# State-space stage: gate and sums of y done by VectorE inside the y bank, and part of the products taken from states kept in the B bank

## The chip, the cores and the metric

The kernel runs on one core of a Trainium2 chip. The metric is the device time of one execution in microseconds (us); the time before is the median of three runs. One further execution was profiled.

## The reference, cut to what matters

The program is a chain of layers. The first is a state-space block of 12 layers over a tensor of 8 images x 1024 tokens x 64 channels; the others (convolution, attention, graph, slices, experts) are not touched. One layer computes, for each image:

```
xn = layernorm(x);  xp = xn @ pw + pb;  z = silu(xp)
for xf, in the order of time forward and backward:
    u     = softplus(xp @ cw + cb)
    delta = softplus((u @ w_delta) @ dtw + dtb);  B, C = u @ w_B, u @ w_C      # 16 states
    h_t   = exp(delta_t * A) * h_(t-1) + delta_t * B_t * u_t                    # per channel, per state
    y_t   = sum over states of h_t * C_t;      out = y + u * D
x = out_forward * z + out_backward * z + x
```

## The kernel before

Two images lie on the 128 partitions (channel by image), 1024 tokens (L) in the free dimension. A *turn* is one layer of one such pair: 12 layers x 4 pairs = 48 turns. In a turn there are 32 *units*, k = 0 to 31: units 0 to 15 are the forward direction, 16 to 31 the backward one, eight to each half (512 tokens) of the sequence. A unit holds four states of one image, spread with the channels over the partitions, in two slices of 512 columns. Couples c = k//2 hold two units.

Every engine runs its own written-out order over k, and semaphores tie them together:

- **TensorE** (`turn`, and `job` for the small products): at each k first `inputs(k+1)` (L304: B of the next unit into one of the two banks `B_ps`, once scan k-1 has read it). At even k `add_y(k/2 - 3)` (L313: four matmuls add two units' products into the one bank `y_ps`), at odd k `exponents` of couple (k//2 + 2) (L286 and L289: 16 matmuls into `ring`, once ScalarE has read the couple before). Then the job of the list `back`. Among these are `sk_0`, `sk_1` at k = 10, 11 (L335, L336: D * (u0 + u1) into the bank `pp`), and `comb0`, `comb1` at k = 6, 30 (L320 to L322: three identity matmuls sum g_fwd, g_bwd and skip into `pp`). All jobs share the one bank `pp`.
- **ScalarE**: at even k `decay(k+2)`, `decay(k+3)` (L428: dA = exp of ring), the jobs' readers (`skip` from `pp`, L469), and at k = 9 the table load for silu, z, and the load back.
- **VectorE**: `scan(k)` (L692: two scans of 512 columns from dA and `B_ps` into one of 8 buffers `h`). After scan k it does `output_aside(k-3)` (L700) for the six units in ASIDE = (3, 6, 15, 17, 20, 24): hC = h * C, 1024 columns. `scale_y` (L711) takes `y_ps` times dx out to SBUF at k = 12, 20, 28 and, for the last group, at k = 4 of the next turn. `gate` (L714) multiplies `pp` by z at k = 7 and 31.
- **GpSimd**: the other 26 products hC = h * C (L603) into 4 buffers (product k waits for the add_y of unit k-4), and eight elementwise operations of 1024 columns for this turn and the next, among them dx1 (L617, at k = 2, after the last scale_y of the turn before), q1 (k = 6) and `update` (L610, x += gz, k = 5).
- **SP** fetches the rows of C, broadcast over partitions, into `Cb`.

In short the names used below: "exponents(n)" is the group of 16 matmuls that TensorE issues at odd k for couple n, "decays(n, n+1)" ScalarE's reading of them.

Of the kernel before, what the change touches and what calls it, by code (L numbers as in the profile page):

```python
# [2 lines left out]
P = 128  # L3
# [55 lines left out]
def ssm_stage(nc, x_in, params, consts, selectors, c_rows, x_sb, t_sb):  # L59
# [15 lines left out]
    ASIDE = (3, 6, 15, 17, 20, 24)  # L75

    front = {1: "rest1_0", 3: "rest1_1", 22: "rest0_0", 24: "rest0_1"}
    back = {0: "BC1_0", 1: "low1_0", 2: "BC1_1", 3: "low1_1", 4: "xc_0", 5: "xc_1", 6: "comb0",
# [3 lines left out]
    everything = [jobs[k] for k in range(UNITS) for jobs in (front, back) if k in jobs]  # L82
    own_jobs = [n for n in everything if n[:2] in ("sk", "co") or n[:-2] in ("BC1", "rest1", "low1")]
# [3 lines left out]
    def serial(body, name, last=False):  # L87

        if isinstance(body, int) and body < 0:
            return opening.index(name) + 1  # L90
        i = (own_jobs if last else everything).index(name)
        missing = isinstance(body, int) and body == 0 and i < everything.index("comb0")
        return body * FULL + len(opening) + i + (1 if missing else 0)
# [6 lines left out]
    act_a = Ahead("rstd xn w_d cf_exp cf_ln cb_exp cb_ln dt0_exp dt0_ln lr0 dt1_exp dt1_ln rates")  # L100
    act_e = Ahead("lr1 z")
# [3 lines left out]
    def inside(t, k):  # L105

        return t * (UNITS - len(ASIDE)) + k + 1 - sum(m < k for m in ASIDE)

    def aside(t, k):

        return t * len(ASIDE) + 1 + sum(m < k for m in ASIDE)

    with ExitStack() as ctx:
# [6 lines left out]
        def some(name, shape, count=2):  # L120
# [6 lines left out]
        w_dt, w_d = sb("w_dt", [P, P]), sb("w_d", [P, P])  # L127
# [4 lines left out]
        z, gz, g_fwd, skip = (spare[:, i * L:(i + 1) * L] for i in range(4))  # L132
        g_bwd = sb("g_bwd", [P, HALF])
# [4 lines left out]
        digit = sb("digit", [PARTS, HALF], bf16)  # L138
        dA, hst, hC, Cb = (some(n, [P, L], count) for n, count in (("dA", DECAYS), ("h", STATES), ("hC", OUTS), ("Cb", ROWS)))
# [11 lines left out]
        scanned, prod_ready, aside_ready, y_taken, updated = (  # L151
            sem(n) for n in ("scanned", "prod_ready", "aside_ready", "y_taken", "updated"))
# [33 lines left out]
        def after_product(engine, t, k):  # L186

            if k < 0:
                t, k = t - 1, k + UNITS
            if isinstance(t, int) and t < 0:  # L190
                return
            if k in ASIDE:
                engine.wait_ge(aside_ready, aside(t, k))
            else:
                engine.wait_ge(prod_ready, inside(t, k))
# [9 lines left out]
        with nc.Block() as block:  # L205
# [53 lines left out]
            def _(pe):  # L259
# [34 lines left out]
                def inputs(t, k, last):  # L294

                    if k >= UNITS:
                        t, k = t + 1, k - UNITS
                    d, half, jq, b = unit(k)
                    if k == 0:
                        pe.wait_ge(job_read, serial(t - 1, "low0_1"))  # L300
                    elif k == NST:
                        pe.wait_ge(job_read, serial(t, "low1_1", last))
                    ge(pe, scanned, t * SCANS + 2 * (k - 2) + 2)
                    M(B_ps[k % 2][:, :], sel[:, 2 * jq + b, :], Bpart[d][:, halves[half]], start=True, stop=True).then_inc(b_made, 1)  # L304

                def add_y(t, c):
# [3 lines left out]
                    for k in (2 * c, 2 * c + 1):  # L310
                        after_product(pe, t, k)
                    for s in range(4):
                        added = M(y_ps[strip(s), :], stack[:, 0:STRIP], hC[(2 * c + s // 2) % OUTS][:, halves[s % 2]],  # L313
                                  start=c % 4 == 0, stop=c % 4 == 3)
                    added.then_inc(y_added, 1)

                def combine(t, half):

                    pe.wait_ge(y_taken, t * GROUPS + (4, 3)[half])
                    M(pp[:, :], ident, g_fwd[:, halves[half]], start=True, stop=False)  # L320
                    M(pp[:, :], ident, g_bwd[:, :], start=False, stop=False)
                    M(pp[:, :], ident, skip[:, halves[half]], start=False, stop=True).then_inc(job_made, 1)  # L322

                def own(t, name, last):
# [8 lines left out]
                    elif name[:2] == "sk":  # L333
                        pe.wait_ge(act_ahead, act_a.after("w_d", t))
                        M(pp[:, :], w_d[:, :], u[0][:, in_half(name)], start=True, stop=False)  # L335
                        M(pp[:, :], w_d[:, :], u[1][:, in_half(name)], start=False, stop=True).then_inc(job_made, 1)  # L336
                    elif name == "comb0":
                        combine(t - 1, 0)
                    elif name == "comb1":
                        combine(t, 1)  # L340
# [32 lines left out]
                def job(t, name, first, last):  # L373
# [6 lines left out]
                    elif not (first and name == "comb0"):  # L380
# [31 lines left out]
                pe.wait_ge(job_read, serial(TURNS - 1, "comb1", True))  # L412
                combine(TURNS - 1, 0)

            @block.scalar
            def _(act):
# [40 lines left out]
                def own(t, name, last):  # L457
# [10 lines left out]
                    elif name[:2] == "sk":  # L468
                        A(skip[:, in_half(name)], pp[:, :], ACT.Copy).then_inc(job_read, 1)  # L469
# [43 lines left out]
                def between(t, k):  # L513
# [7 lines left out]
                    elif k == 12:  # L521
                        A(w_d[:, :], ident, ACT.Copy, scale=vec(V_D)).then_inc(act_ahead, 1)
# [16 lines left out]
                def early(t, k, first, last):  # L539
# [5 lines left out]
                    elif k == 9:  # L545
                        nc.scalar.preload_act_table_set("silu_and_others")
                        if not first:
                            act.wait_ge(job_read, serial(t, "comb0", last))
                        A(z, xp[:, :], ACT.Silu).then_inc(act_early, 1)
                        nc.scalar.preload_act_table_set("natural_log_exp_and_others")  # L550

                def job(t, name, last):

                    if name is None or name[:4] == "comb":
# [7 lines left out]
                def turn(t, first, last):  # L562

                    for k in range(UNITS):
# [5 lines left out]
                        early(t, k, first, last)  # L570
# [24 lines left out]
            def _(pool):  # L595
                G = nc.gpsimd

                def output_part(t, k):
# [4 lines left out]
                    G.tensor_tensor(in_two(hC[k % OUTS]), in_two(hst[k % STATES]), spread(k), ALU.mult).then_inc(prod_ready, 1)  # L603
# [4 lines left out]
                def update(t):  # L608

                    G.tensor_tensor(x_of(t + PAIRS), x_of(t + PAIRS), gz[:, :], ALU.add).then_inc(updated, 1)  # L610

                def early(t, k, first, last):
# [5 lines left out]
                    elif k == 5 and not first:  # L618
                        pool.wait_ge(job_read, serial(t, "comb0", last))
                        update(t - 1)  # L620
# [4 lines left out]
                def ahead(t, k):  # L625
# [6 lines left out]
                    elif k == 14:  # L632
                        pool.wait_ge(act_ahead, act_a.after("cf_ln", t))
                        if running:
                            pool.wait_ge(job_made, serial(body, "sk_1"))
                        softplus(u[0], 0)
                    elif k == 16:
                        pool.wait_ge(act_ahead, act_a.after("cb_ln", t))
                        softplus(u[1], 1)
# [19 lines left out]
                def turn(t, first, last):  # L659

                    for k in range(UNITS):
                        if k not in ASIDE:
                            output_part(t, k)
                        early(t, k, first, last)
# [6 lines left out]
                turn(0, True, False)  # L671
                with pool.Fori(1, TURNS - 1) as it:
                    turn(it, False, False)
                turn(TURNS - 1, False, True)
                pool.wait_ge(job_read, serial(TURNS - 1, "comb1", True) + 1)
                update(TURNS - 1)

            @block.vector
            def _(dve):
                V = nc.vector  # L680

                def scan(t, k):
# [12 lines left out]
                def output_aside(t, k):  # L695
# [3 lines left out]
                    ge(dve, y_added, t * COUPLES + (k - OUTS) // 2 + 1)  # L699
                    V.tensor_tensor(in_two(hC[k % OUTS]), in_two(hst[k % STATES]), spread(k), ALU.mult).then_inc(aside_ready, 1)  # L700

                def scale_y(t, group):

                    dve.wait_ge(y_added, t * COUPLES + 4 * (group + 1))
                    d, half, _, _ = unit(GROUP * group)
                    if group == 0:
                        dve.wait_ge(pool_ahead, pool_a.after("dx0", t))
                    elif group == 2:
                        dve.wait_ge(pool_early, pool_e.after("dx1", t))
                    out = g_fwd[:, halves[half]] if d == 0 else g_bwd[:, :]  # L710
                    V.tensor_tensor(out, dx[d][:, halves[half]], y_ps[:, :], ALU.mult).then_inc(y_taken, 1)  # L711

                def gate(half):
                    V.tensor_tensor(gz[:, halves[half]], z[:, halves[half]], pp[:, :], ALU.mult).then_inc(job_read, 1)  # L714

                def turn(t, first, last):

                    for k in range(UNITS):
                        scan(t, k)
                        if k - 3 in ASIDE:  # L720
                            output_aside(t, k - 3)
                        if k == 4 and not first:
                            scale_y(t - 1, 3)
                        elif k == 7 and not first:
                            dve.wait_ge(job_made, serial(t, "comb0", last))
                            gate(0)
                        elif k in (12, 20, 28):
                            scale_y(t, (k - 12) // GROUP)
                        elif k == 31:
                            dve.wait_ge(job_made, serial(t, "comb1", last))  # L730
                            dve.wait_ge(act_early, act_e.after("z", t))
# [2777 lines left out]
```

## Time and profile before

| | |
|---|---|
| median of 3 runs | 10425.17 us (10395.93 to 10428.9) |
| profiled execution, its own time | 10459.02 us |
| its span | 10457.2 us |
| state-space stage, from the first read of the rates to the last | 642.8 to 6136 us of the span |
| TensorE, VectorE, GpSimd, ScalarE busy, of a turn of 117.1 us | 94.1, 90.1, 86.6, 72.0 us |

The profile's page gives the busy time of each engine over the whole span; the stage of the change is a bit more than half of it. In a row of time order the columns are start, duration, engine, line, operation, output<-inputs and how many instructions were merged, and in square brackets the idle time before it and who ended it.

### The profile page before, as it was taken

How to read it: one execution, taken by the hardware profiler on the slowest of the kernel's cores; microseconds unless marked ns; L12 is line 12 of the kernel's file. 1: busy time of each engine (PE TensorE's matmuls, PEld its weight loads, DVE VectorE, ACT ScalarE, POOL GpSimd, SP SyncE). 2: the span in 40 equal slices, each digit the busy share in tenths (PEclk: the TensorE clock that was granted, in tenths of full speed). 3: DMA queues.
4: the chain of work that ended last, by engine and by line, in shares of the span. 5: the costliest groups of instructions: out<-in, count | busy, mean ns of one | idle time of the engine just before them, and what ended most of it. 6: DMA issues, size and time to landing. Idle time of an engine off the chain costs nothing. (4 is left out here: it accounts for less than half of the span.)

```text
span 10457.2 us, 141133 instructions
## 1 busy us (share of the span) xinstructions
PE 8121.1 (78%) x46087; PEld 3466.5 (33%) x46087; DVE 6897.7 (66%) x7530; ACT 5220.6 (50%) x7189; POOL 6066.0 (58%) x3431
## 2 busy tenths in 40 slices
PE   0158778887888788877887878789978999985769
PEld 0112222222222222222222223323336777763532
DVE  8747777777777777777777773367745555544144
ACT  0046666666666666666666642256734554441123
POOL 0047777777777777777777764320027777764047
PEclk8579999999999999999999988789969999985579
DMA  0032222222222222222222231000022222220022
GB/s 10 0 81 79 78 82 82 78 78 79 83 82 77 77 80 84 76 79 80 84 78 77 79 94 9 3 8 1 1 7 43 28 28 26 27 26 7 0 67 89
DMA packets 258965, 561.47 MB, mean 54 GB/s; under 512 B 102019, under 2 KB 125571, under 8 KB 256435
## 3 DMA queue, kind: packets, MB, share of 16 engines
q1 hardware_dynamic: 211538, 540.50, 18.4%
q0 software_dynamic: 47136, 17.04, 3.7%
q8 instruction: 189, 3.10, 0.1%
q14 instruction: 102, 0.83, 0.0%
HBM read 504.92 MB, written 50.92 MB: 53 GB/s over the span
## 5 line engine op out<-in xcount | busy, mean ns | idle before, releaser
L603 POOL TENSOR_TENSOR hC<-h,Cb 128x1024 f32<-128x1024 f32 x1248 | 3085.1, 2488 | 1287.1 <-PE y_ps L313 1275.8
L692 DVE TENSOR_TENSOR_SCAN h<-dA,B_ps 128x512 f32<-128x512 f32 x1536 | 1763.9, 1203 | 509.3 <-PE B_ps L304 276.4
L692 DVE TENSOR_TENSOR_SCAN h<-dA,h,B_ps 128x512 f32<-128x512 f32 x1536 | 1856.5, 1261 | 267.6 <-PE B_ps L304 154.2
L428 ACT ACTIVATE dA<-ring 128x1024 f32<-128x1024 f32 x1536 | 1482.0, 1019 | 359.9 <-PE ring L289 353.2
L286 PE MATMUL ring<-delta,rates 32*128 32x512 f32 x6144 | 973.1, 705 | 707.7 <-ACT dA L428 617.1
L2774 POOL DMA_INDIRECT g_got<-scratch_node,g_idx x1152 | 1147.2, 996 | 359.9 <-issue 350.8
L2824 PE MATMUL g_pick<-g_third,g_hot 128*128 128x256 bf16 x10752 | 1262.5, 274 | 0.0
L2824 PEld LDWEIGHTS g_pick<-g_third,g_hot 128*128 128x128 bf16 x10752 | 1021.0, 98 | 204.5 <-issue 82.1
L289 PE MATMUL ring<-q,stk 32*128 32x512 f32 x6144 | 933.3, 680 | 0.0
L313 PE MATMUL y_ps<-hC,stk 128*32 128x512 f32 x6144 | 821.4, 607 | 4.4 <-POOL hC L603 4.4
L2870 ACT ACTIVATE g_hot<-g_fill 128x512 bf16<-128x512 f32 x896 | 485.8, 594 | 652.2 <-PE g_fill L2807 651.1
L2935 DVE COPY_PREDICATED g_pick<-g_bits,g_pick 128x512 f32<-128x512 int32 (+3 forms) x896 | 368.8, 412 | 538.8 <-PE g_pick L2824 515.0
L286 PEld LDWEIGHTS ring<-delta,rates 32*128 32x128 f32 x6144 | 254.3, 193 | 1138.4 <-ACT dA L428 846.0
L304 PE MATMUL B_ps<-Bpart,sel 96*128 96x512 bf16 x1536 | 596.0, 388 | 30.6 <-DVE h L692 30.3
L1465 ACT ACTIVATE g_both<-g_ab 128x1024 f32<-128x1024 f32 x512 | 497.2, 1023 | 215.3 <-PE g_ab L1387 214.7
L2619 POOL DMA_INDIRECT scratch_place<-r_adst,start_idx x64 | 63.1, 986 | 917.0 <-DVE r_adst L2654 897.8
L700 DVE TENSOR_TENSOR hC<-h,Cb 128x1024 f32<-128x1024 f32 x288 | 568.1, 1972 | 18.8 <-PE y_ps L313 18.8
L1387 PE MATMUL g_ab<-g_query,g_key 32*128 32x512 f32 x2048 | 498.7, 636 | 9.5 <-ACT g_both L1465 9.5
L289 PEld LDWEIGHTS ring<-q,stk 32*128 32x128 f32 x6144 | 354.9, 209 | 402.1 <-issue 402.1
L1523 DVE TENSOR_REDUCE g_mrow<-g_top 128x1 f32<-128x1024 f32 x256 | 313.5, 1225 | 233.4 <-PE g_top L1415 224.2
L271 PE MATMUL pp<-digit,minus 96*96 96x512 bf16 x384 | 167.4, 436 | 313.4 <-ACT digit L449 227.4
L2250 PE MATMUL o_ps<-o_con,o_key 128*128 128x128 f32 x224 | 50.6, 420 | 451.7 <-DVE o_key L2303 370.3
(514 smaller groups left out, 13066.3 us busy)
## 6 DMA issues: line engine op xcount, KB each, us to landing
Cb<-scratch_c_rows SPq DMA_DIRECT2D x3072, 128.0 KB, 2.7
eb_share<-scratch_gate_rows SPq DMA_DIRECT2D x128, 256.0 KB, 3.5
par<-in_ssm SPq DMA_DIRECT2D x48, 643.5 KB, 3.9
scratch_edge<-g_out SPq DMA_DIRECT2D x64, 384.0 KB, 2.3
g_got<-scratch_node,g_idx POOLq DMA_INDIRECT x1152
scratch_c_rows<-rows SPq DMA_DIRECT2D x192, 64.0 KB, 2.4
scratch_place<-s_zero SPq DMA_DIRECT2D x4, 1024.0 KB, 10.6
g_tgt<-scratch_place SPq DMA_DIRECT2D x1, 4096.0 KB, 15.1
```

The source lines that it names most:

```text
L286: M(ring[s // 2][:, halves[s % 2]], rates[strip(s), jq * P:(jq + 1) * P], delta[d][strip(s), halves[half]], start=True, stop=False)
L289: made = M(ring[s // 2][:, halves[s % 2]], stack[strip(s), :], q[d][strip(s), halves[half]], start=False, stop=True)
L304: M(B_ps[k % 2][:, :], sel[:, 2 * jq + b, :], Bpart[d][:, halves[half]], start=True, stop=True).then_inc(b_made, 1)
L313: added = M(y_ps[strip(s), :], stack[:, 0:STRIP], hC[(2 * c + s // 2) % OUTS][:, halves[s % 2]], start=c % 4 == 0, stop=c % 4 == 3)
L428: A(dA[k % DECAYS][:, :], ring[k % 2][:, :], ACT.Exp, scale=-1.0).then_inc(e_read, 1)
L603: G.tensor_tensor(in_two(hC[k % OUTS]), in_two(hst[k % STATES]), spread(k), ALU.mult).then_inc(prod_ready, 1)
L692: V.tensor_tensor_scan(out[:, ::step], dA[k % DECAYS][:, halves[dh]][:, ::step], B_ps[k % 2][:, ::step], begin, ALU.mult, ALU.add).then_in ...
L700: V.tensor_tensor(in_two(hC[k % OUTS]), in_two(hst[k % STATES]), spread(k), ALU.mult).then_inc(aside_ready, 1)
L1387: last = M(pair_ps[h][:, halves[branch]], key[p % 3][rows, j * P:(j + 1) * P], query[p % 3][rows, halves[half]], start=True, stop=True)
L1465: A(both[g % 2][:, h, :, :].rearrange("p a t -> p (a t)"), pair_ps[h][:, :], ACT.Exp).then_inc(exped, 1)
L2774: nc.gpsimd.indirect_dma_start(out=got[g][:, j, :], out_offset=None, in_=node_tbl, in_offset=Off(ap=idx[b % 2][:, at + j:at + j + 1], axis ...
L2824: last = nc.tensor.matmul(to, ones[:, q, v, k, :], third[part][:, v * RESTS:(v + 1) * RESTS, :].rearrange("p r f -> p (r f)"), start=(v == ...
```

## The change

The four identity or D products on TensorE (`sk`, `comb`) go away. ScalarE writes skip0 = D * u0 and skip1 = D * u1 itself (two activations of 1024 columns, k = 10 and 11; D is kept in one column instead of a diagonal matrix). VectorE works in the bank `y_ps` in place: a forward group takes two operations (times dx, plus skip, out to g_fwd), a backward group five (times dx, plus skip, plus g_fwd, times z, and the sum with x written to x). They stand one unit later than scale_y did: after scans 13, 21, 29 and 5 of the next turn. `y_taken`, for which the next group's add_y waits, comes after the last of them. GpSimd's `update` and VectorE's `gate` go.

The six ASIDE units go back to GpSimd. In six others, SPLIT = (9, 11, 14, 25, 27, 30), the second of the two scans writes its states over B in `B_ps`; right after it VectorE multiplies them by C from there into `hD` (512 columns, three new buffers), and GpSimd does only the first half of that unit's product (512 columns). `inputs(k+2)` then also waits for that product.

```diff
-    ASIDE = (3, 6, 15, 17, 20, 24)
+    SPLIT = (9, 11, 14, 25, 27, 30)
+    SUMS = 10
...
-        g_bwd = sb("g_bwd", [P, HALF])
+        hD = some("hD", [P, HALF], 3)
...
                     ge(pe, scanned, t * SCANS + 2 * (k - 2) + 2)
+                    if k - 2 in SPLIT:
+                        pe.wait_ge(split_ready, split_done(t, k - 2))
...
-                def combine(t, half):
-                    pe.wait_ge(y_taken, t * GROUPS + (4, 3)[half])
-                    M(pp[:, :], ident, g_fwd[:, halves[half]], start=True, stop=False)
-                    M(pp[:, :], ident, g_bwd[:, :], start=False, stop=False)
-                    M(pp[:, :], ident, skip[:, halves[half]], start=False, stop=True).then_inc(job_made, 1)
...
-                        A(w_d[:, :], ident, ACT.Copy, scale=vec(V_D)).then_inc(act_ahead, 1)
+                        A(d_kept[:, :], vec(V_D), ACT.Copy).then_inc(act_ahead, 1)
...
+                    elif k in (10, 11):
+                        d = k - 10
+                        act.wait_ge(act_ahead, act_a.after("d_kept", t))
+                        act.wait_ge(pool_ahead, pool_a.after(f"u{d}", t))
+                        ge(act, y_taken, t * GROUPS)
+                        A(skip[d][:, :], u[d][:, :], ACT.Copy, scale=d_kept[:, :]).then_inc(act_early, 1)
...
+                    if k in SPLIT:
+                        G.tensor_tensor(hC[k % OUTS][:, halves[0]], hst[k % STATES][:, halves[0]],
+                                        Cb[k // 2 % ROWS][:, halves[k % 2]], ALU.mult).then_inc(prod_ready, 1)
...
+                        if dh == 1 and k in SPLIT:
+                            out = B_ps[k % 2][:, :]
...
+                def output_split(t, k):
+                    dve.wait_ge(scanned, t * SCANS + 2 * k + 2)
...
+                    V.tensor_tensor(split_out(k), Cb[k // 2 % ROWS][:, halves[k % 2]], B_ps[k % 2][:, :], ALU.mult).then_inc(split_ready, 1)
...
+                def forward_half(t, group):
+                    V.tensor_tensor(y_ps[:, :], dx[0][:, halves[half]], y_ps[:, :], ALU.mult).then_inc(summed, 1)
+                    own_sum(t, group + 1)
+                    V.tensor_tensor(g_fwd[:, halves[half]], skip0[:, halves[half]], y_ps[:, :], ALU.add).then_inc(y_taken, 1)
...
+                def backward_half(t, group):
+                    V.tensor_tensor(y_ps[:, :], dx[1][:, halves[half]], y_ps[:, :], ALU.mult).then_inc(summed, 1)
+                    own_sum(t, done + 1)
+                    V.tensor_tensor(y_ps[:, :], skip1[:, halves[half]], y_ps[:, :], ALU.add).then_inc(summed, 1)
+                    own_sum(t, done + 2)
+                    V.tensor_tensor(y_ps[:, :], g_fwd[:, halves[half]], y_ps[:, :], ALU.add).then_inc(summed, 1)
+                    own_sum(t, done + 3)
+                    V.tensor_tensor(y_ps[:, :], z[:, halves[half]], y_ps[:, :], ALU.mult).then_inc(summed, 1)
+                    own_sum(t, done + 4)
+                    V.tensor_tensor(x, x, y_ps[:, :], ALU.add).then_inc(y_taken, 1)
...
-                        if k == 4 and not first:
-                            scale_y(t - 1, 3)
+                        if k == 5 and not first:
+                            backward_half(t - 1, 3)
-                        elif k in (12, 20, 28):
-                            scale_y(t, (k - 12) // GROUP)
+                        elif k in (13, 21):
+                            forward_half(t, (k - 13) // GROUP)
+                        elif k == 29:
+                            backward_half(t, 2)
```

## Rows read from the trace of the kernel before

**Rows 1.** The page: busy time, share and instructions of each engine

```profile
PE 8121.1 (78%) x46087; PEld 3466.5 (33%) x46087; DVE 6897.7 (66%) x7530; ACT 5220.6 (50%) x7189; POOL 6066.0 (58%) x3431
```

**Rows 2.** Line 537, once a turn (min/median/max ns, first and last start); one turn's windows row

```profile
L537 ACT ACTIVATE rates<-par x48: 612/629/632, 642.8 to 6135.9; 128x512 f32<-128x512 f32 x48
...
2039.40:2156.50 117.10, 94.11 (x483) 28.97 (x483) 90.06 (x77) 72.00 (x93) 86.60 (x37) 0.94 0.29 80
```

**Rows 3.** Groups by line and shape, 2000 to 2800 us, which is 6.85 turns

```profile
L700 DVE TENSOR_TENSOR hC<-h,Cb 128x1024 f32<-128x1024 f32 x41 | 81.5, 1989 | 2.8 <-PE y_ps L313 2.8
...
L335 PE MATMUL pp<-u,w_d 128*128 128x512 f32 x28 | 18.8, 758 | 0.0
...
L320 PE MATMUL pp<-t_sb,con 128*128 128x512 f32 x28 | 15.7, 643 | 0.3
...
L520 ACT ACTIVATE xc<-xc,par 128x1024 f32<-128x1024 f32 x7 | 8.6, 1231 | 0.0
```

**Rows 4.** Groups by line and shape, whole span: VectorE at PSUM, GpSimd's products

```profile
L2935 DVE COPY_PREDICATED g_pick<-g_bits,g_pick 128x512 f32<-128x512 int32 x224 | 155.7, 695 | 515.7 <-PE g_pick L2824 515.0
...
L711 DVE TENSOR_TENSOR t_sb<-dx,y_ps 128x512 f32<-128x512 f32 x96 | 66.0, 688 | 404.5 <-PE y_ps L313 404.5
...
L714 DVE TENSOR_TENSOR t_sb<-t_sb,pp 128x512 f32<-128x512 f32 x96 | 65.2, 679 | 46.2 <-PE pp L322 46.2
...
L603 POOL TENSOR_TENSOR hC<-h,Cb 128x1024 f32<-128x1024 f32 x1248 | 3085.1, 2488 | 1287.1 <-PE y_ps L313 1275.8 <-DVE h L692 10.2
```

**Rows 5.** TensorE in order of time: exponents(4) to (9), sk_1, add_y(3)

```profile
2066.73 1.14 PE L286 MATMUL ring<-delta,rates 32*128 32x512 f32 x8
...
2074.03 1.14 PE L286 MATMUL ring<-delta,rates 32*128 32x512 f32 x8
...
2080.72 1.14 PE L286 MATMUL ring<-delta,rates 32*128 32x512 f32 x8 [1.15 <-ACT dA L428]
...
2089.13 1.97 PE L286 MATMUL ring<-delta,rates 32*128 32x512 f32 x8 [2.54 <-ACT dA L428]
...
2092.73 1.13 PE L335 MATMUL pp<-u,w_d 128*128 128x512 f32 x2
...
2094.87 1.06 PE L313 MATMUL y_ps<-hC,stk 128*32 128x512 f32 x8
...
2098.53 1.14 PE L286 MATMUL ring<-delta,rates 32*128 32x512 f32 x8 [0.66 <-ACT dA L428]
...
2104.19 1.14 PE L286 MATMUL ring<-delta,rates 32*128 32x512 f32 x8
```

**Rows 6.** VectorE in order of time, the same stretch

```profile
2065.51 0.69 DVE L711 TENSOR_TENSOR g_bwd<-dx,y_ps 128x512 f32<-128x512 f32 x1 [2.76 <-PE y_ps L313]
...
2088.35 2.45 DVE L692 TENSOR_TENSOR_SCAN h<-dA,h,B_ps 128x512 f32<-128x512 f32 x2 [1.74 <-ACT dA L428]
...
2096.09 0.69 DVE L711 TENSOR_TENSOR t_sb<-dx,y_ps 128x512 f32<-128x512 f32 x1 [5.30 <-PE y_ps L313]
```

**Rows 7.** ScalarE in order of time: decays(12, 13), skip of sk_1, decays(14, 15)

```profile
2087.13 1.94 ACT L428 ACTIVATE dA<-ring 128x1024 f32<-128x1024 f32 x2
...
2094.76 0.60 ACT L469 ACTIVATE t_sb<-pp 128x512 f32<-128x512 f32 x1 [5.19 <-PE pp L336]
...
2096.38 1.93 ACT L428 ACTIVATE dA<-ring 128x1024 f32<-128x1024 f32 x2
```

**Rows 8.** Windows: busy PE, PEld, DVE, ACT, POOL, then granted clock

```profile
2066.70:2068.70 2.00, 1.98 (x18) 0.76 (x17) 2.00 (x3) 1.00 (x2) 2.00 (x2) 1.00 0.92 240
...
2089.10:2092.70 3.60, 3.57 (x16) 1.14 (x16) 1.70 (x2) 0.46 (x1) 2.44 (x2) 0.53 0.00 0
```

**Rows 9.** VectorE in the slice attention, each operation reading the one before

```profile
9687.30 0.29 DVE L2104 TENSOR_REDUCE s_r<-s_sw 128x8 f32<-128x128 f32 x1
9687.62 0.29 DVE L2107 TENSOR_TENSOR s_sw<-s_sw,s_r 128x128 f32<-128x128 f32 x1
```

**Rows 10.** GpSimd in order of time: dx1

```profile
2067.95 2.36 POOL L617 TENSOR_TENSOR dx<-delta,u 128x1024 f32<-128x1024 f32 x1
```

More of the change, by code:

```diff
@@ L98, in after, with split_done @@
             return turn * len(self.names) + self.names.index(name) + 1
-    act_a = Ahead("rstd xn w_d cf_exp cf_ln cb_exp cb_ln dt0_exp dt0_ln lr0 dt1_exp dt1_ln rates")
-    act_e = Ahead("lr1 z")
+    act_a = Ahead("rstd xn d_kept cf_exp cf_ln cb_exp cb_ln dt0_exp dt0_ln lr0 dt1_exp dt1_ln rates")
+    act_e = Ahead("lr1 z skip0 skip1")
     pool_a = Ahead("xhat u0 u1 delta0 dx0 q0 delta1")
     pool_e = Ahead("dx1 q1")
[L105 to L111, printed above, removed]
+    def split_done(t, k):
+        return t * len(SPLIT) + SPLIT.index(k) + 1
     with ExitStack() as ctx:
@@ L191, in after_product, with split_out @@
                 return
[L192 to L195, printed above, removed]
+            engine.wait_ge(prod_ready, t * UNITS + k + 1)
+        def split_out(k):
+            return hD[SPLIT.index(k) % 3][:, :]
         def spread(k):
@@ L332, in own @@
                         take_off(1)
[L333 to L340, printed above, removed]
                 def ahead(t, name):
@@ L379, in job @@
                             ahead(t + 1, name)
-                    elif not (first and name == "comb0"):
+                    else:
                         own(t, name, last)
@@ L569, in turn @@
                         job(t, back.get(k), last)
[L570 removed]
+                        early(t, k, first)
                         if not last:
@@ L634, in ahead @@
                         if running:
-                            pool.wait_ge(job_made, serial(body, "sk_1"))
+                            pool.wait_ge(act_early, act_e.after("skip0", body))
                         softplus(u[0], 0)
@@ L657, in ahead, with turn @@
                         softplus(delta[1], 1)
-                def turn(t, first, last):
+                def turn(t, last):
                     for k in range(UNITS):
-                        if k not in ASIDE:
-                            output_part(t, k)
-                        early(t, k, first, last)
+                        output_part(t, k)
+                        early(t, k)
                         if not last:
@@ L670, in _ @@
                     ahead(0, k)
-                turn(0, True, False)
+                turn(0, False)
                 with pool.Fori(1, TURNS - 1) as it:
[L673 to L676, printed above, removed]
+                    turn(it, False)
+                turn(TURNS - 1, True)
             @block.vector
@@ L710, in scale_y @@
[L710 to L714, printed above, removed]
+                    V.tensor_tensor(y_ps[:, :], dx[0][:, halves[half]], y_ps[:, :], ALU.mult).then_inc(summed, 1)
+                    dve.wait_ge(act_early, act_e.after("skip0", t))
@@ L719, in turn @@
                         scan(t, k)
[L720 to L734 removed]
+                        if k in SPLIT:
+                            output_split(t, k)
+                        if k == 5 and not first:
[4 more added lines that the diff above has]
+                            backward_half(t, 2)
                 turn(0, True, False)
@@ L739, in _ @@
                 turn(TURNS - 1, False, True)
-                scale_y(TURNS - 1, 3)
-                dve.wait_ge(job_made, serial(TURNS - 1, "comb1", True) + 1)
-                gate(0)
+                backward_half(TURNS - 1, 3)
 Q_COLS = 64
```

73 lines of the change are left out of this document (39 added, 34 removed), and 2 rows, old and new, of the table back.

## The prediction, on record before the changed kernel ran

> **What bounds the kernel now.** The page comes first: TensorE, VectorE, GpSimd and ScalarE are busy for 78, 66, 58 and 50% of the span [rows 1], so no engine alone is the bound. Only the state-space stage is changed, so I then ask how long a turn is: line 537 runs once a turn, and its 48 starts lie 5493.1 us apart, 116.9 us for each of 47 turns; a windows row of one of them shows TensorE busy 94.1 of 117.1 us, VectorE 90.1, GpSimd 86.6, ScalarE 72.0 [rows 2]. All four wait for each other. So a saving counts only where the chain from one exponents group to the next runs through it, and I read the time order of TensorE, VectorE and ScalarE in one turn side by side.
>
> The exponents groups 4 to 9 start at 2066.73, 2074.03, 2080.72, 2089.13, 2098.53 and 2104.19 [rows 5]: gaps of 7.3, 6.7, 8.4, 9.4 and 5.7 us. A group takes about 1.93 us at full clock (1.14 and a second half as long, overlapping). The long gaps have these reasons:
> - (4) to (5): behind exponents(4) come xc_1, inputs(7), add_y(0), and comb0, three pairs of matmuls in `pp`; nothing waits, TensorE is full.
> - (6) to (7): ScalarE loads the silu table and back, and so decays(12, 13) start only at 2087.13 [rows 7]; TensorE waited 2.54 us for them.
> - (7) to (8): exponents(7) runs at a granted clock of 0.53 [rows 8] and takes 3.6 us (2089.13 to 2092.73) instead of 1.93. Then comes sk_1 at 2092.73, for which ScalarE has been waiting 5.19 us; ScalarE copies it at 2094.76, does xn, and only then decays(14, 15) at 2096.38 [rows 7], which releases exponents(8) at 2098.53. VectorE meanwhile has waited 5.30 us for add_y(3), which stands behind sk_1 in TensorE's order, before it could scale y and go on with scan 13 [rows 6].
>
> **The change, part by part.**
> *TensorE.* sk and comb go: comb0 and comb1 are three pairs of about 0.64 us a matmul each, 15.7 us in 6.85 turns for the first of three lines, so 3 x 15.7 / 6.85 = 6.9 us a turn; sk is 18.8 / 6.85 = 2.7 us for its first line and somewhat less for its second, 4.9 in all [rows 3]. TensorE loses 11 to 12 us of work a turn. Most of it filled waits.
>
> *VectorE.* One operation with a PSUM input takes 0.69 us at 512 columns [rows 4]; followed by an independent one, that one starts about 0.60 us after its start (2096.09, next scan at 2096.70). One that waits for the one before starts 0.03 us after its end (0.29 us long, 0.32 apart) [rows 9], so a dependent step is 0.72. A forward half is 0.72 + 0.60 = 1.3, a backward half 4 x 0.72 + 0.60 = 3.5, a split product about 0.7. That is 2.6 + 7.0 + 4.3 = 13.9 us a turn. Out go six asides of 1.99 us on the mean, four scale_y and two gates: 11.9 + 2.4 + 1.3 = 15.6 [rows 3, 4]. VectorE's load falls by about 1.7 us only, but it is also placed differently. The trace has no scan or tensor_tensor that writes PSUM. Lower bound: nothing more than now. Upper bound: twice the duration, +0.69 and +1.2 us. The nearest row is a copy that reads and writes one bank in place at 0.695 us for 512 columns [rows 4], so I take no extra.
>
> *GpSimd.* Six full products come back, 6 x 2.36 (L617 has the same shape and takes 2.36 [rows 10]), six are halved (each between 1.2, half, and 2.36, if width did not count; a half is taken), and update (2.36) goes: 14.2 - 7.1 - 2.4 = +4.7 us a turn. Against it: products run together with asides take longer, 2.488 on the mean over 26 [rows 4] against 2.36, which gives 26 x 0.13 = 3.3 back. It waits about 1276 / 48 = 26.6 us a turn for y_ps [rows 4], which is the cover. The asides of 1.99 on the mean against 1.2 alone show the same contention from VectorE's side; each new VectorE operation has one SBUF input, and L711 kept 0.69 with GpSimd busy beside it. The Trainium skill (SBUF — State Buffer, "Who interferes with whom") says that a VectorE instruction with two SBUF inputs contends with a GpSimd instruction that reads SBUF and one with at most one does not; the trace agrees, and a contention of the new operations, were there any, would be outside this sum.
>
> *ScalarE.* Two skip copies of 0.60 become two activations of 1024 columns; the nearest with a per-partition scale takes 1.23 us [rows 3]. +1.3 us, at k = 10 and 11, behind decays(12, 13), where ScalarE waited 5.2 us: hidden.
>
> **The sum, along the chain.**
> *Exponents(4) to (5), now 7.3 us.* Say (4) starts at F. VectorE no longer waits 2.76 us for add_y(15) after scan 4 [rows 6]; scan 5 fills that gap and ends near F, the backward half ends near F + 3.5. add_y(0) waits for it (F + 3.6 instead of F + 3.2). Scan 6 starts at F + 3.5 and ends at F + 5.9; inputs(8) wait for that, then exponents(5) at F + 6.3. comb0 is gone. Gain 1.0 us. What is behind the wait: add_y(0), and on GpSimd dx1, which must wait until F + 3.5 (it started at F + 1.2 [rows 10]), 2.3 us later, with the products 3 to 8 and xhat behind it. Product 3 is then done near F + 8.2, and add_y(1), which needs it, would come at about F + 9.6: 1.4 us of cover. xhat ends about when exponents(7) end, so xn is not late.
> *(5) to (7).* ScalarE's chain (var, lr1, decays, table loads) sets it. No change.
> *(7) to (9), now 15.1 us.* Say (7) starts at E, at the low clock still, and ends at E + 3.6. Decays(14, 15) no longer wait for sk_1 and run to E + 5.7; TensorE does inputs(13), add_y(3), xp_0, inputs(14) (0.32, 1.0, 0.96 and 0.32 us) to E + 6.3, exponents(8) to E + 8.2, xp_1 to E + 9.2; ScalarE reads it by E + 10.1 and does decays(16, 17) to E + 12.0, behind which exponents(9) start. Gain 15.06 - 12.0 = 3.0 us. The forward half (1.3 us after scan 13) is under exponents(8).
> *(9) to (16) and to the turn's end.* ScalarE and TensorE alternate over softplus and the digits of B; nothing there is removed. The backward half at k = 29 adds 2.9 us to VectorE, where gate and its wait (2 us) and comb1 (2.7 us on TensorE) leave; I find exponents of the next turn within 0.3 us of where they were. Zero.
> Together 4.0 us a turn. Against it stands the clock: it fell to 0.53 behind TensorE's waits [rows 8], costs 1.7 us at each exponents group, and TensorE will idle more. I take one more slow group in three turns, 0.6 us. Net 3.4 x 47 = 160 us. From the profiled 10459 that is 10299; the median of the runs is 34 us lower than that execution, so about 10265.
>
> The Trainium skill (TensorE: Matmul & The Clock Gate, Part 1) says that the throttled state is the default and activity releases it. It speaks against a change that takes matmuls out of TensorE's gaps; by it the second rival below gains weight.
>
> **The rivals.**
> 1. *The forecast*: 1.8 to 5 us a turn gained, 10190 to 10340. Chance 0.60.
> 2. *The clock takes it back*: with comb0 and sk_0 gone, exponents(5) or (6) also run at the low level. One more slow group each turn costs 1.7 us and leaves 2.3, 10317, still in the forecast's band; two leave 0.6 us a turn, 10397. For it: VectorE's hold of y_ps adds idle of 1.2 us before and after add_y(0). Against: that stretch stays busy by two thirds, and before, waits of 1 us there drew no fall. Chance 0.17, half of it within 0.3%.
> 3. *Slower*: the same mechanism from three more slow groups a turn on, (5), (6) and one behind the backward half at k = 29 or a digit wait: 3 x 1.7 = 5.1 against 4.0, +1.1 us a turn, 10477; four give 10557. Three is the point from which it decides. Chance 0.15.
> 4. *Much faster*: the 11 us of matmuls were all on the chain, 11 x 47 = 520, 9910. Against it stand TensorE's and ScalarE's waits for each other. Some way towards it (over 5 us a turn): 0.08.
>
> If writes to PSUM cost double, the backward half at k = 5 grows by 2.8 us and uses up (4) to (5) and a part of the rest; then, at 0.6 to 1.5 us a turn left, the time is 10355 to 10400, inside rival 2's place.
>
> A difference of 0.3% (31 us, 0.66 us a turn) is about what a measurement of this kernel can tell from no change. Faster: 0.60 + 0.08 + half of 0.17 = 0.76; within: 0.09; slower: 0.15. Range: 10190 to 10440, which leaves out rival 4 and most of rival 3; the forecast's own is 10190 to 10340.
>
> **What would show it.** After: line 537 113.5 us apart instead of 116.9; no 5 us wait of VectorE for y_ps after scan 12; exponents(7) and (9) 12 us apart; (4) to (5) near 6.3; backward halves 3.5 us; split products 0.7; GpSimd's full products 2.36 on the mean and its busy time about 88 us a turn. Wrong it is if the mean granted clock of a turn falls from 0.94 [rows 2] to under 0.91, if dx1 and with it xhat push xn, or if a scan into `B_ps` takes more than 1.3 us.

## The result and the profile after

The changed kernel takes 10368.21 us (median of 12 runs, 10350.42 to 10377.1) against 10426.92 us (12 runs) of the kernel before: ratio 0.9947, interval 0.9939 to 0.9955. It is faster by 58.7 us, 37% of the 160 us forecast, and lies outside the forecast's own range, inside the wide one. The page and the row of the rates, against [rows 1, 2]:

```profile
PE 7775.9 (75%) x45127; PEld 3315.3 (32%) x45127; DVE 6828.6 (66%) x7914; ACT 5267.9 (51%) x7189; POOL 6139.5 (59%) x3671
...
L522 ACT ACTIVATE rates<-par x48: 612/629/630, 642.7 to 6064.4; 128x512 f32<-128x512 f32 x48
...
642.70:6064.40 5421.70, 4112.08 (x21681) 1214.73 (x21681) 4151.93 (x3934) 3430.90 (x4326) 4126.14 (x1922) 0.92 0.29 80
```

TensorE lost 345 us of work and the span 109. In the stage the 47 turns take 115.4 us each instead of 116.9, so the profiled pair shows 71 us there; the other 37 us of the 109 lie in stages that the change doesn't touch, and the medians, 58.7 us apart, don't show them. The last row is the windows view of the stage, with the granted clock third from the end: its mean is 0.92, where it was 0.94 in the turn of [rows 2] and in the whole stage.

The operations came out near their estimates. Groups by line and shape of the stage after (busy, mean ns, idle before):

```profile
L598 POOL TENSOR_TENSOR hC<-h,Cb 128x1024 f32<-128x1024 f32 x1227 | 2868.6, 2353 | 758.2 <-PE y_ps L317 748.4 <-DVE h L681 9.8
...
L595 POOL TENSOR_TENSOR hC<-h,Cb 128x512 f32<-128x512 f32 x282 | 359.5, 1275 | 222.5 <-PE y_ps L317 222.5
L681 DVE TENSOR_TENSOR_SCAN B_ps<-dA,h,B_ps 128x512 f32<-128x512 f32 x282 | 356.1, 1263 | 0.0
L693 DVE TENSOR_TENSOR hD<-Cb,B_ps 128x512 f32<-128x512 f32 x282 | 193.8, 687 | 34.6 <-DVE B_ps L681 10.1 <-PE y_ps L317 9.7 <-DMA Cb<-scratch_c_rows 0.3
...
L541 ACT ACTIVATE t_sb<-u,d_kept 128x1024 f32<-128x1024 f32 x94 | 102.7, 1147 | 0.0
...
L720 DVE TENSOR_TENSOR y_ps<-t_sb,y_ps 128x512 f32<-128x512 f32 x94 | 65.4, 696 | 3.4
```

A scan over its own B bank takes 1.263 us (1.261 into SBUF before), an operation in the y bank 0.696, GpSimd's full product 2.353 instead of 2.488 on the mean [rows 4], near the 2.36 that was forecast without the asides beside it. So the load fell as forecast. The place where the time went shows in TensorE's order. First exponents(7), (8), (9), against [rows 5]; from 2139.74 on, exponents(0), (1), (2) and (5):

```profile
2073.37 2.06 PE L282 MATMUL ring<-delta,rates 32*128 32x512 f32 x8 [4.34 <-ACT dA L415]
...
2079.58 1.14 PE L282 MATMUL ring<-delta,rates 32*128 32x512 f32 x8
...
2085.24 1.14 PE L282 MATMUL ring<-delta,rates 32*128 32x512 f32 x8
...
2139.74 1.14 PE L282 MATMUL ring<-delta,rates 32*128 32x512 f32 x8 [2.13 <-ACT rates L522]
...
2142.53 0.63 PE L317 MATMUL y_ps<-hC,stk 128*32 128x512 f32 x3 [0.46 <-DVE x_sb L727]
...
2145.62 0.61 PE L304 MATMUL B_ps<-Bpart,sel 96*128 96x512 bf16 x1 [2.03 <-DVE hD L693]
2146.16 2.09 PE L282 MATMUL ring<-delta,rates 32*128 32x512 f32 x8
...
2154.91 1.14 PE L282 MATMUL ring<-delta,rates 32*128 32x512 f32 x8
...
2170.16 1.07 PE L317 MATMUL y_ps<-hC,stk 128*32 128x512 f32 x8 [0.70 <-DVE x_sb L727]
2172.33 0.54 PE L304 MATMUL B_ps<-Bpart,sel 96*128 96x512 bf16 x1 [1.10 <-DVE h L681]
2172.80 2.09 PE L282 MATMUL ring<-delta,rates 32*128 32x512 f32 x8
```

(7) to (9) is 11.87 us, where 12.0 was forecast and 15.06 stood before. But at 2146.16 exponents(1) and at 2172.80 exponents(5) have the doubled duration of the low level, behind waits for VectorE: the backward half and the product of split unit 30, then the backward half and scan 6. There comb1 and comb0 stood. The kernel before, exponents(0), comb1 and exponents(1):

```profile
2158.67 1.14 PE L286 MATMUL ring<-delta,rates 32*128 32x512 f32 x8 [1.79 <-ACT rates L537]
...
2161.92 1.13 PE L320 MATMUL pp<-t_sb,con 128*128 128x512 f32 x2
2162.88 1.02 PE L321 MATMUL pp<-g_bwd,con 128*128 128x512 f32 x2
2163.74 1.02 PE L322 MATMUL pp<-t_sb,con 128*128 128x512 f32 x2
2164.60 0.38 PE L304 MATMUL B_ps<-Bpart,sel 96*128 96x512 bf16 x1
2164.91 1.14 PE L286 MATMUL ring<-delta,rates 32*128 32x512 f32 x8
```

TensorE goes from comb1 into exponents(1) without a wait and at full clock; (0) to (1) is 6.24 us there and 6.42 in the changed kernel's turn above, so the wait took comb1's place almost exactly. The windows view of that stretch in the changed kernel, granted clock third from the end: ahead of exponents(1), over exponents(1), and over exponents(7):

```profile
2143.60:2146.10 2.50, 0.48 (x1) 0.11 (x1) 2.46 (x4) 0.20 (x1) 2.39 (x2) 0.80 0.53 156
2146.10:2149.90 3.80, 3.80 (x18) 1.24 (x17) 3.80 (x4) 0.00 (x0) 2.26 (x1) 0.50 0.13 36
...
2073.30:2077.00 3.70, 3.63 (x17) 1.24 (x17) 1.64 (x2) 3.21 (x4) 2.49 (x2) 0.54 0.00 0
```

Ahead of exponents(1) TensorE was busy 0.48 of 2.50 us, then ran at 0.50, the 1.2 GHz level, to the end of the group.

One turn is not enough, since the turns differ. The table has the start and length of each exponents group, from the time order of TensorE, for turns 3 to 47. "Gap" is the mean distance in us from the start of this group to the start of the next. "Low" is the share of turns in which the group's 16 matmuls take over 2.4 us: at full clock they take 2.0, otherwise 2.4 to 3.8. The last line is the sum of the shares of all 16 groups. The columns behind "changed" are experiments, told below:

```
       before      changed     fill30      sums_only   skip_on_act before_busy_3  busy_5      busy_7_moved
group  gap   low   gap   low   gap   low   gap   low   gap   low   gap   low      gap   low   gap   low
0      6.52  .18   6.42  0     7.27  .24   6.80  0     6.68  .31   6.51  .04      7.12  .62   5.92  0
1      6.00  0     8.49  1     6.00  0     8.08  1     6.00  0     6.00  0        6.05  0     6.00  0
4      7.29  0     6.58  0     6.48  0     6.50  0     7.39  0     7.29  0        6.46  0     6.46  0
5      6.70  0     7.93  .82   7.08  .24   6.91  .16   6.69  0     6.70  0        6.70  0     6.70  0
7      9.24  .91   6.21  1     6.54  1     6.51  1     6.19  1     7.73  0        6.20  0     5.21  0
10     9.86  .82   10.17 1     10.16 1     10.17 1     10.17 1     8.50  0        8.51  0     8.51  0
11     8.13  1     7.97  1     7.97  1     7.98  1     7.98  1     6.32  0        6.32  0     6.32  0
13     8.29  .47   7.21  0     8.74  .76   8.23  .56   8.18  .38   8.28  .87      7.21  0     7.69  .33
turn   116.99      115.45      115.19      116.03      113.93      112.49         109.24      107.72
low groups a turn
       3.58        4.82        4.51        4.98        3.69        1.82           1.00        0.56
```

The groups left out differ by under 0.3 us between before and after. Between these two: (4) -0.72, (7) -3.03, (13) -1.08, all others -0.44 together, against (1) +2.49 and (5) +1.24, which makes -1.54 us a turn.

The gain at (13) is the clock too. In the kernel before, the gap behind (13) is 9.52 us in the 21 turns in which (13) is low and 7.21 in the 24 in which it isn't; in the changed kernel it is 7.21 in all of them. Parted in the same way, a low group costs 1.66 us at (10) (10.15 against 8.50, before) and 1.50 at (5) (8.20 against 6.70, changed). The price of a low group is not one number.

### The profile page after: what moved, and what is told of

Its sections match the earlier page's. It is cut to its first block and busy times, and to the rows that moved or that the text cites. A ratio compares the mean times of both kernels' runs of the same rounds, so it can differ in the third digit from the quotient of the medians.

```text
span 10348.6 us, 138739 instructions
## 1 busy us (share of the span) xinstructions
PE 7775.9 (75%) x45127; PEld 3315.3 (32%) x45127; DVE 6828.6 (66%) x7914; ACT 5267.9 (51%) x7189; POOL 6139.5 (59%) x3671
## 5 line engine op out<-in xcount | busy, mean ns | idle before, releaser
L598 POOL TENSOR_TENSOR hC<-h,Cb 128x1024 f32<-128x1024 f32 x1248 | 2917.6, 2353 | 767.8 <-PE y_ps L317 757.9
L681 DVE TENSOR_TENSOR_SCAN h<-dA,h,B_ps 128x512 f32<-128x512 f32 x1248 | 1539.7, 1267 | 461.7 <-PE B_ps L304 394.1
L282 PE MATMUL ring<-delta,rates 32*128 32x512 f32 x6144 | 1072.6, 773 | 783.3 <-ACT dA L415 672.5
L285 PE MATMUL ring<-q,stk 32*128 32x512 f32 x6144 | 984.0, 715 | 0.0
L317 PE MATMUL y_ps<-hC,stk 128*32 128x512 f32 x5568 | 849.5, 623 | 65.3 <-DVE x_sb L727 58.4
L285 PEld LDWEIGHTS ring<-q,stk 32*128 32x128 f32 x6144 | 387.3, 229 | 463.3 <-issue 463.3
L595 POOL TENSOR_TENSOR hC<-h,Cb 128x512 f32<-128x512 f32 x288 | 367.1, 1275 | 223.5 <-PE y_ps L317 223.5
L304 PEld LDWEIGHTS B_ps<-Bpart,sel 96*128 96x128 bf16 x1536 | 153.1, 100 | 801.9 <-issue 400.1
```

The source lines that it names most:

```text
L282: M(ring[s // 2][:, halves[s % 2]], rates[strip(s), jq * P:(jq + 1) * P], delta[d][strip(s), halves[half]], start=True, stop=False)
L285: made = M(ring[s // 2][:, halves[s % 2]], stack[strip(s), :], q[d][strip(s), halves[half]], start=False, stop=True)
L317: added = M(y_ps[strip(s), :], stack[:, 0:STRIP], product_, start=c % 4 == 0, stop=c % 4 == 3)
```

## Experiments

Theory C: the chain gained what was forecast, and the clock took most of it back, because the matmuls that left had kept TensorE busy through short waits. Rival W: the new waits themselves (VectorE's hold of y_ps, split 30 ahead of inputs(0), dx1 behind the backward half) are the loss. A third reading, S, came with the later runs: behind a slow group there is slack, so that curing it gains little. Each ratio is to the kernel before, measured beside that run.

**fill30.** `pp` gets three matmul pairs, never read, where comb1 stood.

```diff
+                        if not last and k == 30:
+                            begin(t + 1, "BC1_0", False)
+                            for _ in range(3): M(pp[:, :], ident, con[:, 0:HALF], start=True, stop=True)
```

> The changed kernel, with three extra matmul pairs (identity times constants into the pp bank, never read) at k = 30, where comb1 stood. Theory C (the clock): with comb1 gone TensorE idles 2 us for the product of split unit 30, exponents(1) run at the low level in every turn (3.70 us instead of 2.00) and that is most of the loss; then here exponents(1) are at full clock in nearly every turn and the gap (1) to (2) falls from 8.49 us to about 6.9; the fill pushes inputs(0) back by some 0.7 us, so a turn is 0.9 to 1.7 us shorter than in the changed kernel, 115.45 to about 114.2, ratio to the kernel before about 0.989. Rival W (the wait itself, split 30 behind the backward half, is the loss and the clock only goes along): the gap (0) to (2) stays or grows by the fill, turn 115.4 to 116.2, ratio 0.995 to 0.998.

Measured: 10356.96 us, ratio 0.9935 (0.9918 to 0.9952). TensorE around it:

```profile
2140.41 2.84 PE L377 MATMUL pp<-con 128*128 128x512 f32 x6
2143.09 0.38 PE L305 MATMUL B_ps<-Bpart,sel 96*128 96x512 bf16 x1
2143.40 1.14 PE L283 MATMUL ring<-delta,rates 32*128 32x512 f32 x8
```

2.8 us of work that nobody needs removed the wait and the low level: (1) to (2) is back at 6.00 in every turn. From (0) to (2) it is 13.27 us, against 14.91 in the changed kernel and 12.52 before; W had expected no fall there. So C holds at this place, while 0.75 us of the 2.4 lost stays. But C's turn of 114.2 us did not come: (13) is now low in 76% of the turns, where it never was in the changed kernel, and that cost 1.53 us. Net -0.26 us a turn; the ratio doesn't part from the changed kernel's and lies between C's number and W's.

**fill6_30.** Three more pairs at k = 6.

> As fill30, with three such pairs at k = 6 too, where comb0 stood. Theory C: exponents(5), slow in 82% of the turns, are at full clock; gap (5) to (6) from 7.93 to 6.7 us; but TensorE has only 1.1 us free before inputs(8), so the fill of 2.7 us may give back 0.7 to 1.6 us in (4) to (5). Turn 113.4 to 114.2 us, ratio 0.984 to 0.989. Rival W: turn 115.4 to 117, ratio 0.995 or above.

Measured: 10403.15 us, ratio 0.9983 (0.9973 to 0.9993), turn 116.10. (5) to (6) fell to 6.69 as C expects, but (4) to (5) rose from 6.58 to 7.97, more than (5) gave: three pairs of matmuls do not fit into 1.1 us of wait. (7) to (8) also rose, from 6.21 to 7.33, and (13) is low in 51% of the turns; why (7) to (8) rose is open. Exponents(5) took the full clock as C says, but turn and ratio are W's numbers.

**sums_only** (SPLIT empty, the six asides on VectorE as before) and **split_only** (the kernel before with the split units instead of the asides).

> Only the first half of the change: sums and gate in the y bank, sk and comb gone; the asides on VectorE as before, no split units. Theory C: the gain at (7) to (8) of 3.0 us belongs to sk's leaving and is here too; exponents(1) have no split product before them, so they are slow more seldom; exponents(5) slow as in the changed kernel. The aside at k = 3, 6 lies behind the backward half on VectorE, 1.2 and 2 us more there, so (5) to (6) may be worse. Turn 114.5 to 115.5 us, ratio 0.990 to 0.995. Rival W (VectorE and its holds set the loss): asides and backward halves add up, turn 116 or more, ratio 0.998 or above.

> Only the second half of the change: split units instead of asides, with sk, comb, gate and update as in the kernel before. Theory C: nothing leaves TensorE, so the clock falls no more often than before; the asides' contention goes, which gave 1.1 us at (13) to (14); GpSimd carries update and the six full products, 7 us more. Turn 116 to 117 us, ratio 0.993 to 1.000. Rival W: split 30 delays inputs(0) here too, turn 117 to 118, ratio 1.000 to 1.005.

Measured: 10404.74 us, 0.9988 (0.9977 to 0.9998), and 10400.72 us, 0.9981 (0.9971 to 0.9991). Sums alone have most of the gain at (7), -2.74, and most of the loss at (1), +2.08 with no split unit 30: comb1's leaving and the backward half make it, the split product adds 0.4. C had expected (1) to be low more seldom here, and it was low in every turn. Turn and ratio of sums_only (116.03 us, 0.9988) miss C's numbers (115.5 at most, 0.990 to 0.995) and are W's: (13) is low in 56% of the turns, and its gap is 1.02 us longer than in the changed kernel, more than the 0.58 that part the two turns. So the total agrees with W, but the clock at (13) is enough to explain it. Split alone has three low groups a turn, fewer than before, and gains 0.9 us a turn, as C said; W's loss by split 30 did not come, (0) to (1) being 6.24 us. Its expectation put 1.1 us at (13) down to the contention with the asides; with the asides gone and (13) low in a third of the turns the gap is 8.05, and 7.21 in the turns in which (13) is at full clock, so that was the clock too.

**skip_on_act.** The kernel before, sk off TensorE, ScalarE writes skip = D * u0 at k = 10; D * u1 is left out of the sum.

```diff
-            10: "sk_0", 11: "sk_1"
+                    elif k == 10:
+                        A(skip[:, :], u[0][:, :], ACT.Copy, scale=d_kept[:, :]).then_inc(act_early, 1)
```

> The kernel before with one part of the change alone: the sk jobs leave TensorE, ScalarE writes skip = D * u0 itself at k = 10. It leaves D * u1 out of the sum. Asides, scale_y, comb, gate and update as before. If the gain of 3.0 us at (7) to (8) is sk_1's leaving, that gap is 6.2 to 7.2 us here (scale_y still stands before scan 13), and as comb stays, exponents(1) and (5) keep the full clock: turn 114 to 115 us, ratio 0.980 to 0.990, better than the whole change. If the gain needed VectorE's new order (two steps after scan 13), the gap stays above 8 us and the ratio at 0.993 to 1.0.

Measured: 10320.79 us, ratio 0.9901 (0.9885 to 0.9917), better than the whole change, though with one ScalarE activation fewer, that of D * u1. (7) to (8) is 6.19 us, with (7) still at the low level:

```profile
2054.34 1.70 PE L286 MATMUL ring<-delta,rates 32*128 32x512 f32 x8 [4.34 <-ACT dA L425]
...
2058.22 1.07 PE L313 MATMUL y_ps<-hC,stk 128*32 128x512 f32 x8
...
2060.49 1.14 PE L286 MATMUL ring<-delta,rates 32*128 32x512 f32 x8
```

So the 3.0 us are the leaving of the sk jobs and of ScalarE's copies of them. VectorE's new order at k = 13 adds nothing there.

**busy_3, busy_5, before_busy_3.** Matmuls of zero weights that add nothing to `y_ps`, inside TensorE's waits: ahead of exponents(7), (10), (11); in busy_5 also one pair at k = 6 and two at k = 30; before_busy_3 is the kernel before with the first three, but two pairs ahead of (7) where busy_3 has four.

```diff
+                def add_nothing(n):
+                    for _ in range(n):
+                        M(y_ps[:, :], nil[:, :], con[:, 0:HALF], start=False, stop=False, skip_group_check=True)
...
+                        add_nothing({11: 4, 17: 2, 19: 3}.get(k, 0))      # ahead of exponents
+                        add_nothing({6: 1, 30: 2}.get(k, 0))              # behind add_y
```

> The changed kernel with matmuls of zero weights that add nothing to y_ps, placed inside TensorE's waits ahead of exponents(7) (four pairs, 3.9 us, in a wait of 4.3), (10) (two pairs in 2.75 us) and (11) (three in 3.9). Theory C (the clock falls behind TensorE's waits, 1.7 us at each exponents group, and these groups lie on the chain): the three groups, slow in every turn now, are at full clock; each of the gaps (7) to (8), (10) to (11), (11) to (12) falls by 1 to 1.7 us, a turn from 115.45 to 110.5 to 112, ratio 0.972 to 0.981. Rival S (the chain of ScalarE and TensorE has slack behind these groups, so a slow group costs less than 1.7 us, or the fall moves to other groups, as fill30 showed at (13)): turn 113.5 to 115.5 us, ratio 0.987 to 0.995.

> As busy_3, with two such pairs at k = 30 behind add_y(12) and one at k = 6 behind add_y(0). Theory C: exponents(1) and (5) at full clock too, (1) to (2) 6.0 us instead of 8.49, (0) to (1) not over 6.6, (5) to (6) 6.7 instead of 7.93, (4) to (5) as now: 3 us less than busy_3, turn 107.5 to 109 us, ratio 0.960 to 0.968. Rival S: 1 us less than busy_3 or none.

> The kernel before with two, two and three such pairs ahead of exponents(7), (10), (11). Theory C: the level before exponents(7), slow in 91% of the turns, returns; but sk_1 and ScalarE's copy of it stay behind it, so what is left of the change's gain at (7) to (8) shows: that gap 7.5 to 8 us against 6.2 or less in the changed kernel. Turn 112.5 to 114 us, ratio 0.977 to 0.986. Rival S: 115.5 to 117, ratio 0.993 to 1.0.

Measured: 10237.52 us, 0.9825 (0.9809 to 0.9840); 10089.11 us, 0.9684 (0.9668 to 0.9700); 10246.05 us, 0.9832 (0.9817 to 0.9847). Against S, C holds in its size, busy_3 and busy_5 a little short of its numbers. TensorE of busy_5 ahead of exponents(7), then its windows row:

```profile
1996.18 3.60 PE L377 MATMUL y_ps<-con,nil 128*128 128x512 f32 x8
2000.69 1.14 PE L284 MATMUL ring<-delta,rates 32*128 32x512 f32 x8 [0.91 <-ACT dA L425]
...
2000.60:2002.70 2.10, 2.01 (x17) 0.81 (x17) 1.66 (x2) 2.10 (x3) 2.10 (x2) 1.00 0.00 0
```

The group starts no earlier than its decays allow, and runs at 1.00 where the changed kernel had 0.54. Yet (7) to (8) is 6.20 us, as with the low clock: there S is right, and something else ends that gap (below). In the table the gaps of (10) and (11) shrink by 1.66 us each against the changed kernel, that of (1) by 2.44 and that of (5) by 1.24. Between before_busy_3 and busy_5 lie 3.25 us a turn. Of these, (4) and (7) carry 0.83 and 1.53, together 2.4 where the forecast's chain had 4.0; that is what the change is worth apart from the clock, as long as dx1 is late. The rest is the clock again: (13) is low in 87% of the turns in before_busy_3 and in none in busy_5, which has two fillings more.

**before_busy_5, busy_7, dx1_early, busy_7_moved.** More filling (before: k = 23, 27; changed: k = 27, 29); dx1 waiting for the backward half's first operation only; both with SPLIT unit 30 moved to 28.

```diff
-                        ge(pool, y_taken, t * GROUPS)
+                            pool.wait_ge(summed, SUMS * (t - 1) + 7)
```

> The kernel before with its slow groups filled: (7), (10), (11) as in before_busy_3, and one pair each ahead of exponents(13) and (15), slow in 87% of the turns there. Theory C: both return to the full clock, (13) to (14) 7.3 instead of 8.3 us, (15) to (0) 5.8, turn 110.9 to 111.6 us, ratio 0.968 to 0.973. Then, with the clock held in both, the change proper is worth what parts this from busy_5 and busy_7: (7) to (8) 1.5 us and (4) to (5) 0.8, 2.0 to 2.8 us a turn, where with the clock free it was worth 1.5. Rival: with the clock held the change is worth nothing, turn 109.3 or less.

> busy_5 with one more pair ahead of exponents(15) and two (in the pp bank) ahead of exponents(0), the two groups that are still slow in busy_5, in 38% and 62% of the turns. Theory C: all sixteen groups at full clock; (15) to (0) 5.8 us and (0) to (1) 6.5 instead of 7.1, a turn 108.4 to 109.0 us against 109.24, ratio 0.962 to 0.967. Rival: these two lie where ScalarE or VectorE ends the wait anyway (VectorE's backward half at k = 29 holds y_ps), then 109.0 to 109.5, ratio 0.967 to 0.970.

> The changed kernel, GpSimd's dx1 waiting only for the first of the five operations of the backward half (which reads dx1's tile), not for the last. It starts 2.3 to 2.8 us earlier. The prediction held that this wait is covered (1.4 us of cover at add_y(1)): turn 115.2 to 115.5 us, ratio 0.994 to 0.996. Rival: GpSimd's lateness pushes xn or add_y(1) on the path, then 1 us a turn or more is gained, ratio 0.990 or less.

> busy_7 with the split unit 30 moved to 28 and dx1 early. If the wait of inputs(0) for the split product of unit 30 costs beyond the clock, (0) to (1) falls by 0.5 to 0.8 us, turn 107.8 to 108.4, ratio 0.957 to 0.963; if the backward half alone sets it, no difference to busy_7 within 0.2 us a turn.

Measured: before_busy_5 10356.32 us, 0.9894 (0.9879 to 0.9909); busy_7 10107.43 us, 0.9654 (0.9640 to 0.9667); dx1_early 10386.41 us, 0.9920 (0.9906 to 0.9933); busy_7_moved 10012.06 us, 0.9560 (0.9547 to 0.9573). The kernel before took 10469.41 us beside these, 42 more than beside the first result, so their times are not to be held against the earlier ones.

before_busy_5 missed: (13) is held, but now (14) is low in 49% and (0) in 67% of the turns, the turn is 113.6 us, 1.1 longer than with less filling, and that in the fastest of its four executions (10301.09 us). busy_7 cured (0) and (15), but (13) fell low in 49%: its turn is 109.8 against busy_5's 109.2 and the 108.4 to 109.0 expected. Its ratio is the lower one, but over another base, and that leaves open which of the two is faster. Filling is no sure gain one wait at a time.

dx1_early leaves the turn as it was, 115.37: dx1's wait for the backward half, 128.9 us in 47 turns of the changed kernel, is covered as long as exponents(7) are slow. With the clock held it isn't: in busy_7_moved (7) to (8) fell from 6.19 to 5.21. This is GpSimd's xhat and ScalarE's xn behind it, in busy_7:

```profile
1784.22 2.37 POOL L633 TENSOR_TENSOR xc<-xc,sq 128x1024 f32<-128x1024 f32 x1
...
1786.62 1.24 ACT L519 ACTIVATE xc<-xc,par 128x1024 f32<-128x1024 f32 x1 [0.88 <-POOL xc L633]
```

and in busy_7_moved:

```profile
1764.82 2.36 POOL L634 TENSOR_TENSOR xc<-xc,sq 128x1024 f32<-128x1024 f32 x1
...
1768.66 1.23 ACT L519 ACTIVATE xc<-xc,par 128x1024 f32<-128x1024 f32 x1
```

ScalarE waits 0.88 us for xhat in the first and not at all in the second. The turn fell by 2.12 us in all: 0.99 of it at (7), 0.59 at (13), which is low less often, 0.28 at (0), where 0.5 to 0.8 was expected of the move of unit 30. The two edits were not run apart with the clock held; that the 0.99 is dx1's is argued from these rows. The kernel is 4.4% faster than the one before.

## Why the prediction was wrong, step by step

- *The load of each engine, PSUM as a scan's and an operation's output, the half products, ScalarE's copies*: right. GpSimd is at 88 us a turn, as forecast.
- *(4) to (5), gain 1.0*: 0.72.
- *(5) to (7), no change*: missed, +1.24, all of it the low level at (5), which I had put under rival 2.
- *(7) to (9), gain 3.0*: 3.03, and by the cause given (skip_on_act). It holds with exponents(7) low in both kernels; with the clock held the gap shrinks by 1.5 only, from 7.73 to 6.20, until dx1 is early too (5.21).
- *The backward half at k = 29, zero*: missed, +2.4 from (0) to (2). As long as I counted time alone, VectorE's 2.9 us and comb1's 2.7 cancelled. But one is work on TensorE and the other a wait. Turned into a wait, it dropped the clock in every turn.
- *dx1, covered*: right here; once the clock is held it is worth about 1.0 us a turn, with the move of unit 30 in the same run.
- *The clock, 0.6 us a turn for a third of a slow group*: this is the term that failed. (4) and (7) gained 3.75 us, close to the 4.0; all other gaps together lost 2.2 and not 0.6. The two groups beside comb went from never low to 1.00 and 0.82 of the turns, 3.7 us in the two gaps, while (13) gained 1.1 by losing its low share. Both halves of the term were too small: there are 1.24 more low groups a turn (4.82 against 3.58), and the two new ones cost 2.49 and 1.50 us each, not 1.7. My argument against rival 2, that waits of 1 us had drawn no fall there before, left out that these waits stood between matmuls that the change removes. The Trainium skill (TensorE: Matmul & The Clock Gate, Part 1), weighed there and then not priced, says that activity releases the throttle; fill30 and busy_5 agree: with matmuls in the wait the gap behind exponents(1) is 2.4 to 2.5 us shorter.

Rival 2, given 0.17, has the mechanism, and (5) is one of its two groups; the group behind the backward half at k = 29, which is (1), stood in rival 3. The time, 1.5 us a turn gained by the profile, lies between the forecast's band and rival 2's 0.6, because (13) happened to give 1.1 back: nothing in the prediction foresaw that. The sign set for the clock, a mean under 0.91, did not show (0.92), though the clock was what failed; a mean over the turn hides which groups on the chain are low. Line 537 was to be 113.5 us apart and is 115.4. What stays open is why (13) falls low in some kernels and not in others: its low share is 0 in the changed kernel and in busy_5, 0.76 in fill30 and 0.91 in busy_3, and these four are alike around it.

## What to carry to other kernels

When work leaves TensorE, ask of each piece whether it stood on the chain (sk_1) or filled a wait (comb): the first is a gain, the second can lower the clock of what follows. A low group cost between nothing ((7) in the changed kernel) and 2.5 us ((1)) here, by what stands behind it. Price a wait that takes the place of matmuls by the next group at both levels, and read the granted clock group by group, over many turns, before and after. If waits remain, idle matmuls inside them, not longer than they are, can be worth more than the change (3% here), but each set must be measured, since other groups can fall low in their turn.

## What the runs showed that was not expected

- Matmuls with zero weights hold the clock as others do: exponents(7), (10), (11) went from low in every turn to never (busy_5).
- The turns of the kernel before are not alike: 113.8 to 121.7 us in one execution, in an order that partly repeats. Those of the changed kernel are 116.0 and, every fifth or sixth, 112.9; these are the eight turns in which exponents(5) are at full clock.
- The low level costs each of the gaps behind (10) and (11) 1.66 us for 16 matmuls of 512 columns, at 3.6 against 2.0 us of the group.
